# Even mask tiles turned into signs by GpSimd instead of VectorE

## The diff under test

GpSimd gets the loop that VectorE had: the even tiles of every pair, and tiles 0 and 2 of the last half. It counts `sign_even` as VectorE did. Its program holds nothing else in the main loop, so it takes a tile as soon as the tile has landed. The operation, its operands and the waits of TensorE stay as they were.

```diff
+            def to_sign(q, s):
+                pool.wait_ge(mask_ok[s % RING], 16 * (2 * q + s // RING + 1)).then_inc(mask_seen, 1)
+                nc.gpsimd.tensor_scalar(sign[:, s % RING, :, :], mask_in[:, s % RING, :, :], 2.0, -1.0,
+                                        ALU.mult, ALU.add).then_inc(sign_even, 1)
+            for s in range(0, AHEAD, 2):
+                to_sign(0, s)
+            with pool.Fori(0, PAIRS - 1) as q:
+                for s in range(0, STEPS, 2):
+                    to_sign(q if s + AHEAD < STEPS else q + 1, (s + AHEAD) % STEPS)
+            for s in (4, 6):
+                to_sign(PAIRS - 1, s)
+            for k in LAST_ON_POOL:
+                pool.wait_ge(last_in[k], 16)
+                nc.gpsimd.tensor_scalar(last_sign[:, :, k, 0:HALF], last_mask[:, :, k, 0:HALF], 2.0, -1.0,
+                                        ALU.mult, ALU.add).then_inc(sign_even, 1)
...
-            for s in range(0, AHEAD, 2):
-                to_sign(0, s)
...
                 for s in range(STEPS):
-                    if back and s % 2 == 0:
-                        to_sign(q if s + AHEAD < STEPS else q + 1, (s + AHEAD) % STEPS)
...
             x3_move(q, 1)
-            to_sign(q, 4)
             x3t_lo(q, 1)
-            to_sign(q, 6)
-            for k in LAST_ON_DVE:
-                dve.wait_ge(last_in[k], 16)
-                nc.vector.tensor_scalar(last_sign[:, :, k, 0:HALF], last_mask[:, :, k, 0:HALF], 2.0, -1.0,
-                                        ALU.mult, ALU.add).then_inc(sign_even, 1)
             finish_half(q, 0, spare_ps, last_out[0], True)
```

More of the change, by code:

```diff
@@ L204, in layers_kernel @@
         mask_ok = [sem(f"mask_ok{s}") for s in range(RING)]
+        mask_seen = sem("mask_seen")
         sign_even, sign_odd, slice_used = sem("sign_even"), sem("sign_odd"), sem("slice_used")
@@ L239, in pair_a @@
             return tile[:, :, NEXT:NPV].rearrange("p k (b r) -> p b k r", b=2)
-        LAST_ON_DVE = (0, 2)
+        LAST_ON_POOL = (0, 2)
         LAST_ON_ACT = (1, 3, 4, 5, 6, 7)
@@ L621, in _ @@
             p_lo(KT - 1, 1)
-            def to_sign(q, s):
-                dve.wait_ge(mask_ok[s % RING], 16 * (2 * q + s // RING + 1))
-                nc.vector.tensor_scalar(sign[:, s % RING, :, :], mask_in[:, s % RING, :, :], 2.0, -1.0,
-                                        ALU.mult, ALU.add).then_inc(sign_even, 1)
             def q_diagonal(k):
@@ L972, in last_half @@
                     for k in range(4 * c, 4 * c + 4):
-                        if k in LAST_ON_DVE:
+                        if k in LAST_ON_POOL:
                             pe.wait_ge(sign_even, STEPS // 2 * q + KT // 2 + k // 2 + 1)
```

## The program it belongs to

```python
# x: (32, 64, 1024), mask: (32, 1024, 1024) int32
x = x + L0(x)      # x W0^T + low-rank term picked by an index
x = x + L1(x)      # 64x64 channel mix, weights picked by an index
x = x + L2(x)      # x W2^T + two of eight gated low-rank experts
# the last layer:
output = einsum('bsi,oi->bso', x, W) + b
sign   = 2 * mask - 1
diff   = einsum('bsi,bio->bso', x, sign)
x = x + output + diff * coeff[:, None, None]
```

## Baseline

| | |
|---|---|
| time, median of 3 | 714.02 us (713.65 to 716.07) |
| the profiled execution's own time | 716.07 us |
| its span | 714.2 us |
| PE, PEld busy | 98%, 86% |
| DVE, ACT, POOL busy | 64%, 43%, 1% |
| VectorE's transpose L659, once per pair, at | 281.62 us and 317.66 us |
| mask loads (248 of 512 KB), issue to landing | 5.7 us, median |
| wait of PE for q_lo ahead of the loop | 5.3 us |
| waits of PE for x3b, x3t in the last pair | 1.2 us, 3.7 us |

### One profiled run, no edit

How to read it: one execution, slowest core, us unless ns; L and a number is a source line. 1 busy time by engine, 2 the same in 40 slices (tenths; PEclk the granted TensorE clock), 3 DMA queues, 4 the chain that set the end, 5 groups by cost and what they waited for, 6 DMA issues and landing times.

```text
span 714.2 us, 11661 instructions
## 1 busy us (share of the span) xinstructions
PE 698.1 (98%) x3574; PEld 612.3 (86%) x3574; DVE 457.0 (64%) x1080; ACT 308.9 (43%) x574; POOL 9.5 (1%) x17
## 2 busy tenths in 40 slices
PE   8999999699999999999999999999999999999978
PEld 8999999588888888888888888888888888888857
DVE  5621215756767676767676767676767676858574
ACT  5411214543545353535353535353535353536262
POOL 4000000000000000000000000000000000000000
PEclk9999999989999999999999999999999999999998
DMA  9310146547878787878787878787878787878692
GB/s 330 113 54 29 60 148 205 195 158 255 287 262 278 247 293 244 295 253 290 237 301 246 295 250 292 232 303 241 301 234 301 247 293 240 301 243 299 214 388 82
DMA packets 89518, 170.22 MB, mean 238 GB/s; under 512 B 9762, under 2 KB 14754, under 8 KB 89506
## 3 DMA queue, kind: packets, MB, share of 16 engines
q1 hardware_dynamic: 89218, 169.68, 70.0%
q10 hardware_dynamic: 288, 0.40, 0.3%
HBM read 161.66 MB, written 8.39 MB: 238 GB/s over the span
## 4 chain that ended last, share of the span: by engine, by line
PE 94%; DVE 2%; DMA 2%; ACT 1%; issue 0%; POOL 0%; POOLq 0%
PE d_base L954 23%; PE c L927 23%; PE d_m L963 16%; PE r L850 7%; PE r L904 7%; PE c L850 5%; PE r L893 4%; PE c L943 3%; PE d_base L850 2%; PE c L941 1%; DMA mask_in<-in_mask 1%; ACT x_raw L483 1%; PE c L954 1%; DMA m_raw<-in_w 1%; DVE q_lo L539 1%; PE r L938 0%
## 5 line engine op out<-in xcount | busy, mean ns | idle before, releaser
L927 PE MATMUL c<-pv_hi,yt 128*128 128x448 f32 (+1 forms) x512 | 183.7, 387 | 0.0
L954 PE MATMUL d_base<-q_hi,x3t 128*128 128x512 f32 (+1 forms) x496 | 178.4, 392 | 0.0
L464 ACT ACTIVATE sign<-mask_in 128x1024 fp32r<-128x1024 int32 x124 | 129.2, 1054 | 70.5 <-DMA mask_in<-in_mask 70.1
L963 PE MATMUL d_m<-sign,x3t 128*128 128x512 f32 x480 | 141.9, 392 | 0.0
L483 ACT ACTIVATE x_raw<-x3b 32x128 f32<-32x128 f32 x256 | 78.6, 307 | 85.9 <-DVE x3b L662 42.2
L927 PEld LDWEIGHTS c<-pv_hi,yt 128*128 128x128 f32 x512 | 96.2, 188 | 19.4
L954 PEld LDWEIGHTS d_base<-q_hi,x3t 128*128 128x128 f32 x496 | 93.1, 189 | 18.3
L963 PEld LDWEIGHTS d_m<-sign,x3t 128*128 128x128 f32 x480 | 90.0, 188 | 18.3 <-DVE out_sb L741 0.3
L626 DVE TENSOR_SCALAR sign<-mask_in 128x1024 fp32r<-128x1024 int32 x124 | 84.2, 691 | 25.8 <-DMA mask_in<-in_mask 23.9
L927 PE MATMUL c<-pv_lo,yt 128*128 128x512 f32 (+1 forms) x256 | 97.3, 380 | 0.0
L954 PE MATMUL d_base<-q_lo,x3t 128*128 128x512 f32 (+1 forms) x248 | 96.9, 391 | 0.0
(11 more groups left out here) (127 smaller groups left out, 777.4 us busy)
## 6 DMA issues: line engine op xcount, KB each, us to landing
mask_in<-in_mask SPq DMA_DIRECT2D x248, 512.0 KB, 5.7
x_in<-in_x SPq DMA_DIRECT2D x16, 512.0 KB, 4.3
out_x<-out_sb SPq DMA_DIRECT2D x30, 256.0 KB, 5.4
q_raw<-in_w3t SPq DMA_DIRECT2D x8, 512.0 KB, 5.6
last_mask<-in_mask SPq DMA_DIRECT2D x8, 512.0 KB, 9.7
m_raw<-in_m2ext SPq DMA_DIRECT2D x7, 580.0 KB, 9.4
a_raw<-in_labelers SPq DMA_DIRECT2D x30, 128.0 KB, 2.7
m_raw<-in_w SPq DMA_DIRECT2D x6, 512.0 KB, 3.3
```

The source lines that it names most:

```text
L464: nc.scalar.activation(sign[:, s % RING, :, :], mask_in[:, s % RING, :, :], ACT.Copy, scale=2.0, bias=-1.0).then_inc(sign_odd, 1)
L927: ins = mm(c_ps[h][:, 0:n_cols], yt[:, k, a, :], b[:, k, cols], start=(k == 0 and n == 0), stop=False)
L954: ins = mm(ps, x3t[:, k, a:a + 2, :].rearrange("p b n -> p (b n)"), b[:, k, cols], start=(k == 0 and n == 0), stop=(k == KT - 1 and n == 2))
L963: ins = mm(ps[:, :], x3t[:, k, 2 * b:2 * b + 2, :].rearrange("p l n -> p (l n)"), signs[:, b, :], start=(k == 0), stop=(k == KT - 1))
```

## Timing with the edit

Change in run time: +0.55%.

The changed kernel takes 718.98 us (median of 9, 716.34 to 720.57) beside 714.78 us before: a ratio of 1.0055, 95% interval 1.0042 to 1.0067, slower by about 4 us. The profiled execution took 717.83 us, its span is 715.6 us.

A forecast was written before the change was run, and what follows sets the result against it. TensorE, busy 98% of the span, was taken to bound the kernel; 714.0 us less 0.8 in the last pair plus 1.0 ahead of the loop gave 714.2 us, range 712.6 to 720.5.

The forecast's parts named there:

- the likeliest case: Whole kernel: time within 0.3% of the kernel before, chance 0.57; faster was given 0.11, slower 0.32.
- the strongest other way: Finish of first half, margin 0.33 us: engines hold each other up 0.7 us in 15 pairs, about 720 us; slower 0.32.
- the sum: Whole kernel: 714.0 us, less 0.8 in the last pair, plus 1.0 ahead of the loop, gives 714.2 us.
- GpSimd's pass: One sign tile of 1,024 columns on GpSimd: bounded by 2.3 and 7.0 us, estimated at the lower or less.
- VectorE's conversions lie off TensorE's path: Main loop: taking eight conversions of 0.69 us per pair from VectorE shortens no step of the loop.
- TensorE never waited for a sign: Main loop: GpSimd has 4.5 us for each tile, so TensorE should find its signs ready.
- The gain of 0.8 us in the last pair: Last pair: VectorE no longer waits for a mask before its finish, so TensorE's transposes come up to 0.8 us earlier.
- The cost ahead of the loop: Ahead of the loop: if GpSimd slows VectorE's work on q_lo, the 5.3 us wait grows by perhaps 1 us.

## Looking back

### Why the prediction missed the likeliest case

Measured were about 4 us more than before (718.98 beside 714.78 us); forecast were 714.2 us, hence no difference, with 720 us named as the strongest other way. The range of 712.6 to 720.5 us holds the time, but through that other way and not through the sum.

**The main cause.** GpSimd takes the mask tile of step 12 as soon as it lands, and that falls, within a microsecond, into VectorE's arithmetic for the gates of the experts. A gate instruction of eight columns then takes 0.9 to 1.15 us instead of 0.17 or 0.28, as it ends only with GpSimd's pass of 1.07 us. Behind it VectorE finishes the first half, reading the sums out of PSUM before TensorE may write there again; that finish had only 0.33 us to spare, so TensorE waits and the pair takes 36.5 us instead of 36.0. With that one tile held back until the half is finished the kernel took 716.07 us instead of 718.98; with the last pair's tiles returned to VectorE as well, 715.25, against 715.07 of the kernel before. In ratios to the kernel before, holding the tile back is worth 0.34% with the last pair on GpSimd (1.0055 less 1.0021) and 0.43% with it on VectorE (1.0051 less 1.0008), 2.4 to 3.1 us. At 0.5 us each I estimate five or six pairs of 15 in an ordinary execution; two traces showed three and six, the second one also a seventh long pair, by a stretched subtraction.

**The step that failed: VectorE's conversions lie off TensorE's path, so the move costs nothing in the loop.** The sum had no term for the loop; the runs showed 2.4 to 3.1 us there. The step is right of the work and wrong of its place. VectorE's own order had put the conversion of tile 12 behind the finish of the half (in one middle pair the finish ended at 312.40 us and the conversion began at 312.44). GpSimd, which has nothing else to do, has no such order. The prediction saw this as its rival and assumed that a hold of 0.7 us would come through as 0.4 us in all 15 pairs; the runs showed about 0.5 us in a third of them, so its 6 us were about twice the loop's loss, and that its 720 us lies so near the measured time is in part luck. What it needed was the landing time of tile 12 beside the time of the gates, and both could be worked out from the trace of before: in that middle pair the load was issued at 302.65 us, loads took 5.7 us in the median, which gives about 308.4 as an estimate, and the two gate instructions ran from 307.65 to 308.13.

**GpSimd's pass:** estimated at 2.3 us or less, measured 1.07 us. TensorE never waited for a sign, as forecast. The Trainium skill, GPSIMD Engine Reference, section 4.1 Engine selection, calls GpSimd about line-rate on operations with one input; 1,024 columns in 1.07 us, 1.04 ns a column, agree; VectorE took 0.69 us for the same tile.

**The gain of 0.8 us in the last pair** (a finish no longer behind a late mask) was mis-sized: measured was 0.1 us. With GpSimd's passes cut away, TensorE's wait for the transposes fell from 1.2 to 0.6 us; with the passes it was 1.1 us, as VectorE's two subtractions there took 2.14 us instead of 1.41.

**The cost ahead of the loop** (1 us more of wait for q_lo) did not come in that form: that wait was 4.9 us instead of 5.3. One subtraction took 1.53 us instead of 0.68 beside a pass, and TensorE waited 0.9 us for the gates' low part. None of it reached the loop: from the low parts of the last weight tile to the first sign matmuls both kernels took 37.9 us (111.48 to 149.36 before, 109.88 to 147.79 after), so the term of 1 us measured nothing.

**The last pair.** Three passes stretched eight copies from 1.83 to 4.26 us and TensorE's wait from 3.7 to 4.5 us in the trace of the changed kernel; with the loop's tile 12 held back and the same passes here, the copies took 3.42 us and the wait stayed at 3.7 us, since they ended at 692.37 and ScalarE was busy until 692.57 anyway. So this cost 0 and 0.8 us in two executions. With only these four tiles back on VectorE the kernel took 718.46 us, not clearly less than 718.98; the last pair's share stays open.

### What to carry to other kernels

A conversion that sits at a fixed place of an engine's program is also scheduled by that place; moved to an engine that runs as soon as data lands, it falls where the DMA puts it. Before moving work from VectorE to GpSimd, list VectorE's operations that hold a margin shorter than one GpSimd pass, and see which loads land there. If one does, let that pass wait for the event behind it (here the finished half). Here this cost nothing that shows: TensorE still never waited for a sign tile.

### What the runs showed of the hardware

Which VectorE operations stand still beside a GpSimd pass is sharply divided in these traces. Copies between SBUF tiles (eight took up to 4.26 us instead of 1.83), gate instructions of eight columns (up to 1.15 us instead of 0.28), and subtractions of two SBUF tiles (two took 2.14 us instead of 1.41) were stretched. Operations with one input in PSUM were not, even beside a pass: the update of `out_sb` in the finish of a half is 750 ns in both kernels (120 of each). It works the other way too: a GpSimd pass that started at 429.77, 0.27 us after two VectorE subtractions began, took 1.32 us instead of 1.05 (the kernel after):

```profile
429.50 2.14 DVE L558 TENSOR_TENSOR x3t<-x_raw,x3t 128x512 fp32r<-128x512 f32 x2 [1.53 <-ACT x3t L415]
429.77 1.32 POOL L395 TENSOR_SCALAR sign<-mask_in 128x1024 fp32r<-128x1024 int32 x1 [3.26 <-DMA mask_in<-in_mask]
```

This agrees with the Trainium skill, SBUF — State Buffer, section Who interferes with whom: the two engines share one port pair, locked for a whole instruction.

TensorE's clock differs between executions at the end. After its wait in the last pair (3.7 to 4.5 us) it was granted half rate (1.2 of 2.4 GHz) for a time that varied, or not at all. The windows of the last pair (us; busy and count of PE, PEld, DVE, ACT, POOL; granted clock; DMA share; GB/s) for before, after, and tile 12 held back:

```profile
696.00:700.00 4.00, 4.00 (x13) 3.12 (x12) 1.02 (x2) 3.56 (x4) 0.00 (x0) 0.59 0.71 265
```

```profile
696.00:700.00 4.00, 4.00 (x10) 3.17 (x10) 0.00 (x0) 4.00 (x6) 0.00 (x0) 0.50 0.66 245
700.00:704.00 4.00, 4.00 (x16) 3.16 (x16) 0.75 (x2) 0.80 (x1) 0.00 (x0) 0.82 0.00 0
```

```profile
696.00:700.00 4.00, 4.00 (x20) 3.26 (x18) 0.50 (x1) 3.77 (x4) 0.00 (x0) 1.00 0.62 230
```

In the last of them no half-rate stretch followed a wait of the same 3.7 us. Runs of the kernel before with a mean granted clock of 0.990 took 716.42 us (median of 13), with 0.992 714.56 us (15). So executions of one and the same kernel at two mean clocks lie 2 us apart. At 0.990 alone the changed kernel took 719.28 us (3 runs), with tile 12 held back 717.67 (4 runs). About 1 us of the longer last pair in the trace of the changed kernel goes with this clock: from the end of TensorE's wait to the end of the span it took 19.9 us, against 18.9 us before.
